# Two-layer transformer, first attention stage: the value mean behind the gate, the masking of queries behind the normalisation, small loads ahead of batch two

## The chip, the cores and the metric

One core of a Trainium2 chip runs the whole program, on its five engines: TensorE (PE in the profile, its weight loads PEld), VectorE (DVE), ScalarE (ACT), GpSimd (POOL) and SyncE (SP, which here only issues transfers). Each engine has its own instruction queue and works through it in order; engines wait for each other by semaphores. The metric is the time of one execution on the device in microseconds.

## The reference

Two transformer layers on x of 8 batches x 1024 rows x 256 features. The changed stage computes the second half of the first attention and the gate of the first mixture:

```python
V = proj(Wv, bv); K = proj(Wk, bk)
Q_reduce = jnp.take_along_axis(Q, top_idx[..., None], axis=2)      # 34 queries of each head
attn_scores = jnp.einsum('bhud,bhsd->bhus', Q_reduce, K) / scale
attn_probs = jax.nn.softmax(attn_scores, axis=-1)
context = jnp.einsum('bhus,bhsd->bhud', attn_probs, V)
V_mean = V.mean(axis=2, keepdims=True)
out = jnp.broadcast_to(V_mean, (batch, H, seq_len, HD))
out = out.at[b_idx, h_idx, top_idx].set(context)
...
x = x + (out @ Wo + bo)
...
logits = jnp.einsum('gsd,de->gse', _layernorm(x), gate)
probs = jax.nn.softmax(logits, axis=-1)
```

There are 16 heads of 16 features. Rows of a head that were not picked get the mean of the values; the 34 picked ones get their context.

## The kernel before, in words

The program is a sequence of blocks. `project_and_score` and `pick_queries` find the 34 queries of each head; `attend_and_gate` (line 610) is the stage that the change touches; then follow the shared and the expert feed-forward of layer one, and layer two. Between blocks all engines meet.

`attend_and_gate` runs three jobs for three batches side by side. In step p (p from 0 to 9) it does the attention of batch p (kinds K, V, M, B, S, T, C), the output projection and residual of batch p-1 (A, W, R), and the normalisation and gate of batch p-2 (N, X, G, P, H). The order on TensorE, ScalarE and VectorE is written out by hand in three strings (PE_ORDER, ACT_ORDER, DVE_ORDER, lines 627 to 630), a kind and a piece number for each entry; `units` repeats a string for each step and leaves out what has no batch. So steps 0 and 1 have no N, X and G, and steps 8 and 9 no K, V, M, Y and B. Step 3 is shown in the rows.

What the kinds mean, with the lines of the page:

- K0 to K3: keys, 24 matmuls of 512 columns (helper line 42, into d_sc with d_wks). ScalarE adds the bias and writes them twice, as f32 and f16 (line 976); GpSimd subtracts one from the other (`key_low`, line 757, two operations).
- V0 to V3: values, 12 matmuls of 256 columns each (line 42, with d_wvs); VectorE takes each off PSUM (line 1071). After V3, still within the same entry, VectorE sums the values over the rows (d_vsum, line 1077).
- M0: the mean, a matmul of d_vsum with ones (line 840), then scaled by ScalarE (d_vm, line 983) and written by SyncE to all rows of the batch (line 730). Scores S0 wait for it, because they use the same PSUM bank.
- Y0: `masked` (line 1063), six operations in which VectorE spreads the gathered queries d_qg over the heads' columns, into d_e. B0: their transposes on TensorE (line 852), which wait for Y0.
- N0 to N3: VectorE normalises the eight row tiles of a batch (line 1147), two in each entry. X0 to X3: TensorE transposes them (line 896, into d_pt); X0 waits for all of N0 to N3, X2 and X3 for ScalarE's copy of X0 and X1 (line 1019).
- G0: the gate's matmuls, 32 of 8 columns (line 936), which wait for the copies of X0 to X3. VectorE reads the result (lines 1154 and 1156).
- S, T, C: scores, transposes and context, six chunks; A and W: transposes of the attention output and its projection.

GpSimd does, in step p: `key_low(p)`; `add_bo(p-1)` (line 770, eight additions, x plus the bias of Wo); `add_b2(p-2)` (line 776, eight additions); the gather of the queries of batch p+1 (line 750, six indirect transfers), which waits for Y0 of batch p; and the scatter of the contexts (line 763).

SyncE issues the loads. At the head they are wk, wv, bk, bv_row, `load(0)` and `load(1)` (two tiles of 512 KB and six short index columns each), `load_x(0)` and `load_x(1)` (1 MB each), then wo, gate, bo_row and b2_row, which count on one semaphore, wo_in. TensorE waits for all four ahead of its first keys (line 941), GpSimd ahead of its loop (line 797).

Of the kernel before, what the change touches and what calls it, by code (L numbers as in the profile page):

```python
# [17 lines left out]
P = 128  # L18
B = 8
S = 1024  # L20
D = 256
# [58 lines left out]
def split_load_w(w):  # L80

    return w.rearrange("(c p) n -> p c n", p=P)
# [525 lines left out]
def attend_and_gate(nc, g):  # L608
# [15 lines left out]
    def units(order):  # L624

        return [(kind, p - LAG[kind], int(n)) for p in range(B + 2) for kind, n in order.split() if 0 <= p - LAG[kind] < B]
    PE_ORDER = units("K0 K1 K2 K3 V0 X0 V1 X1 V2 X2 V3 X3 M0 G0 B0 S0 A0 S1 A1 T0 S2 W0 C0 T1 S3 W1 C1 T2 A2 S4 C2 T3 A3 S5 C3 "
                     "T4 W2 C4 T5 W3 C5")
    ACT_ORDER = units("K0 K1 K2 K3 X0 X1 X2 X3 M0 B0 A0 S0 A1 S1 T0 P0 S2 T1 H0 S3 T2 A2 S4 T3 A3 S5 T4 H1 T5 R0")
    DVE_ORDER = units("N0 Y0 N1 N2 N3 V0 V1 V2 V3 G0 B0 S0 S1 T0 P1 S2 W0 C0 T1 S3 W1 C1 T2 S4 C2 T3 S5 C3 T4 W2 C4 T5 W3 R0 C5")  # L630
    with ExitStack() as ctx:
        sb = lambda n, s, d=F32: ctx.enter_context(nc.sbuf_tensor(n, s, d))
        wk, wv = sb("d_wk", [P, DC, D]), sb("d_wv", [P, DC, D])
# [17 lines left out]
        wo, gate = sb("e_wo", [P, DC, D]), sb("e_gate", [P, DC, E])  # L651
        bo_row, b2_row = sb("e_bo_row", [P, D]), sb("e_b2_row", [P, D])
# [17 lines left out]
        w_in, wo_in, ws_hi, ws_lo = (g.sem("d_" + n) for n in ("w_in", "wo_in", "ws_hi", "ws_lo"))  # L670
# [15 lines left out]
        with nc.allow_non_contiguous_dma(reason="bias columns and row numbers"), nc.Block() as block:  # L686
            @block.sync
            def _(sp):
                def load(b):
                    for i in range(2):  # L690
                        sp.dma_start(xs[b % 2][i][:], g.xs[b, i]).then_inc(x_in[b % 2], 16)
                    for n, (hf, h0, nh) in enumerate(CH):
                        r0 = (hf * HH + h0) * TOP
                        sp.dma_start(idx[b % 2][0:nh * TOP, n:n + 1], sel_b[b, r0:r0 + nh * TOP, :]).then_inc(x_in[b % 2], 16)

                def load_x(b):
                    sp.dma_start(x_[b % 2][:], x_b[b]).then_inc(xr_in[b % 2], 16)
                sp.dma_start(wk[:], split_load_w(g.Wk)).then_inc(w_in, 16)
                sp.dma_start(wv[:], split_load_w(g.Wv)).then_inc(w_in, 16)
                sp.dma_start(bk[:], g.bk.rearrange("(c p) -> p c", p=P)).then_inc(w_in, 16)  # L700
                sp.dma_start(bv_row[:], g.bv.rearrange("(a n) -> a n", a=1).to_broadcast([P, D])).then_inc(w_in, 16)
                load(0)
                load(1)
                load_x(0)
                load_x(1)
                sp.dma_start(wo[:], split_load_w(g.Wo)).then_inc(wo_in, 16)
                sp.dma_start(gate[:], split_load_w(g.gate)).then_inc(wo_in, 16)
                sp.dma_start(bo_row[:], g.bo.rearrange("(a n) -> a n", a=1).to_broadcast([P, D])).then_inc(wo_in, 16)
                sp.dma_start(b2_row[:], g.bs2.rearrange("(a n) -> a n", a=1).to_broadcast([P, D])).then_inc(wo_in, 16)
                for p in range(B + 2):  # L710
                    e, f = p - 1, p - 2
                    if 0 <= e < B:
                        sp.wait_ge(put, 16 * NCH * (e + 1))
                        if e >= 2:
                            sp.wait_ge(atp_ok, 4 * (e - 1))
                        sp.dma_start(a_[e % 2][:], attn[e]).then_inc(a_in[e % 2], 16)
                    if 1 <= p < B - 1:
                        sp.wait_ge(v_pj, 4 * p)
                        load(p + 1)
                    if 2 <= p < B:  # L720
                        sp.wait_ge(x1_ok, 4 * (p - 1))
                        load_x(p)
                    if f >= 0:
                        sp.wait_ge(xn_ok, f + 1)
                        sp.dma_start(tab[f][:, :, 0:D], xn[f % 2][:]).then_inc(xn_out[f % 2], 16)
                        sp.wait_ge(xb2_ok, f + 1)
                        sp.dma_start(x1_b[f], x1[f % 2][:]).then_inc(x1_out[f % 2], 16)
                    if p < B:
                        sp.wait_ge(vm_ok, p + 1)
                        sp.dma_start(attn[p], vm[:].unsqueeze(1).to_broadcast([P, ST, D])).then_inc(vm_out, 16)  # L730
                    if f >= 0:
                        sp.wait_ge(pr_ok, f + 1)
                        sp.dma_start(tab[f][:, :, D:D + E], pr[:]).then_inc(pr_out, 16)
                        sp.wait_ge(xs_lo, DC * f + DC)
                        for i in range(2):
                            sp.dma_start(g.xs1[f, i], xe[i][:]).then_inc(xs_out, 16)
                for u in range(2):
                    sp.wait_ge(xn_out[u], 16 * (B // 2))
                    sp.wait_ge(x1_out[u], 16 * (B // 2))
                sp.wait_ge(pr_out, 16 * B)  # L740
                sp.wait_ge(xs_out, 32 * B)

            @block.gpsimd
            def _(pool):
# [20 lines left out]
                            out_offset=bass.IndirectOffsetOnAxis(ap=idx[b % 2][0:ROWS[n], n:n + 1], axis=0)).then_inc(put, 16)  # L765

                def add_bo(e):
                    pool.wait_ge(xr_in[e % 2], 16 * (e // 2) + 16)
                    for c in range(ST):
                        last = pool.tensor_tensor(x_[e % 2][:, c, :], x_[e % 2][:, c, :], bo_row[:], ALU.add)  # L770
                    last.then_inc(xb_ok, 1)
# [22 lines left out]
                                       base=TOP - 1 - TOP * 3 * kk, pattern=[[TOP, HH]],  # L794
                                       channel_multiplier=-1).then_inc(mask3, 1)
                gather(0)
                pool.wait_ge(wo_in, 64)
                for p in range(B + 2):
                    e, f = p - 1, p - 2
                    if p < B:  # L800
# [16 lines left out]
            def _(pe):  # L817
# [90 lines left out]
                    turn_four(tp, a_[e % 2], n % 2, n // 2).then_inc(atp_ok, 1)  # L908

                def project(e, n):  # L910
                    if n % 2 == 0:
                        pe.wait_ge(at_ok, 4 * e + n + 2)
                    else:
                        pe.wait_ge(x1_ok, 4 * e + n)
                    for a in range(2):
                        c = 2 * n + a
                        for k in range(DC):
                            last = pe.matmul(pj[:, a, :], aT[:, k, P * c:P * c + P], wo[:, k, :], start=(k == 0), stop=(k == DC - 1))
                    last.then_inc(pj_ok, 1)
# [18 lines left out]
                    last.then_inc(gt_ok, 1)  # L938

                pe.wait_ge(ws_lo, 2)  # L940
                pe.wait_ge(wo_in, 64)
                for kind, b, n in PE_ORDER:
                    if kind == "K":
                        keys(b, n)
# [112 lines left out]
            def _(dve):  # L1057
# [117 lines left out]
                dve.wait_ge(mask3, 3)  # L1175
                for kind, b, n in DVE_ORDER:
                    if kind == "Y":
# [658 lines left out]
K2 = 2  # L1836
# [889 lines left out]
def two_layers(nc, ins, out):  # L2726

    with ExitStack() as ctx:
# [55 lines left out]
        nc.all_engine_barrier()  # L2784
        g.passed = sem("passed0")
        attend_and_gate(nc, g)
        shared_ffn_and_choice(nc, g)
        expert_ffn(nc, g)
# [33 lines left out]
```

## Time and profile before

| | |
|---|---|
| median of 3 runs | 3802.18 us (3785.9 to 3809.03) |
| the profiled execution | 3807.9 us |
| its span | 3806.1 us |
| PE busy in the span | 3158.9 us (83%) |
| DVE | 1877.4 us (49%) |
| ACT | 1398.1 us (37%) |
| POOL | 1174.5 us (31%) |
| attend_and_gate | from 653.0 us to about 1222 us of the span |
| TensorE's granted clock, whole span | 0.864 of full speed |

In a timeline a row merges neighbouring instructions of one engine and line; in brackets stands the engine's idle time before them and what ended it.

### The profile page before, as it was taken

The numbers are of one execution on the slowest core, as the hardware profiler recorded it, in microseconds if no ns is written. First come the engines' busy times: TensorE is split into PE (matmuls) and PEld (weight loads), VectorE is DVE, ScalarE is ACT, GpSimd is POOL, SyncE is SP. The second block draws the span as 40 slices with busy tenths as digits, with TensorE's granted clock in tenths as the row PEclk, the third lists the DMA queues.
The fourth block names the chain that finished last, engine by engine and source line by source line (L and its number), as shares of the span: only waits on it lengthen the run. The fifth ranks groups of instructions, "written<-read, shape, count | busy, mean of one in ns | idle before, by whom it ended". The sixth has DMA issues, their size and how long they took to land. (4 is left out here: it accounts for less than half of the span.)

```text
span 3806.1 us, 54936 instructions
## 1 busy us (share of the span) xinstructions
PE 3158.9 (83%) x17748; PEld 2060.1 (54%) x17749; DVE 1877.4 (49%) x4397; ACT 1398.1 (37%) x2204; POOL 1174.5 (31%) x1250
## 2 busy tenths in 40 slices
PE   4767775788885999979995878887369999999998
PEld 2323331567674666656664656665246656665565
DVE  5555658465653766445654555555642222222222
ACT  4555565333432443345542333333241111111111
POOL 5222110454643000035531110000014545554444
PEclk8565555898986999989997999998579999999999
DMA  7644351233424122144431111111215555555553
GB/s 180 127 85 93 75 87 33 73 123 103 135 91 134 56 67 67 51 113 95 99 62 39 56 39 40 33 33 34 78 47 139 143 136 137 140 138 130 155 145 80
DMA packets 297749, 351.24 MB, mean 92 GB/s; under 512 B 48443, under 2 KB 235901, under 8 KB 297597
## 3 DMA queue, kind: packets, MB, share of 16 engines
q1 hardware_dynamic: 225020, 272.56, 24.9%
q0 software_dynamic: 47616, 59.84, 9.4%
q10 hardware_dynamic: 24960, 16.84, 1.4%
q8 instruction: 91, 1.49, 0.2%
q14 instruction: 62, 0.50, 0.0%
HBM read 235.20 MB, written 118.07 MB: 93 GB/s over the span
## 5 line engine op out<-in xcount | busy, mean ns | idle before, releaser
L2632 PE MATMUL k_h<-k_w,k_xT 128*128 x1280 | 578.4, 595 | 0.7 <-DVE k_xT L2699 0.7
L2707 DVE TENSOR_TENSOR k_it<-k_h,k_sl 128x512 f32<-128x512 f32 x160 | 110.7, 692 | 628.5 <-ACT k_sl L2679 628.5
L520 DVE TENSOR_REDUCE m_all<-b_ring 128x4 f32<-128x1024 f32 x256 | 299.8, 1216 | 202.2 <-PE b_ring L374 202.2
L374 PE MATMUL b_ring<-b_ks,b_qs 48*128 48x256 f16 x2048 | 264.3, 391 | 145.2 <-ACT b_ring L465 127.3
L2719 POOL DMA_INDIRECT out_dram<-k_y,k_di x160 | 256.9, 1606 | 369.6 <-issue 196.1
L2632 PEld LDWEIGHTS k_h<-k_w,k_xT 128*128 128x128 f32 x1280 | 231.8, 191 | 232.2 <-issue 232.1
L2617 PE MATMUL k_yp<-k_wo,k_iT 128*128 x1280 | 311.3, 387 | 0.9 <-ACT k_iT L2671 0.9
L2679 ACT ACTIVATE k_sl<-k_h 128x512 f32<-128x512 f32 x160 | 95.7, 598 | 463.5 <-PE k_h L2632 463.5
L465 ACT ACTIVATE b_ring<-b_ring 128x1024 f32<-128x1024 f32 x256 | 252.3, 1009 | 33.2 <-PE b_ring L374 23.4
L374 PEld LDWEIGHTS b_ring<-b_ks,b_qs 48*128 48x128 f16 x2048 | 86.1, 113 | 319.3 <-ACT b_ring L465 230.6
L2617 PEld LDWEIGHTS k_yp<-k_wo,k_iT 128*128 128x128 f32 x1280 | 235.1, 194 | 28.8 <-issue 1.6
L1666 POOL DMA_INDIRECT g_tk<-tab,g_eidx x64 | 78.4, 1226 | 470.1 <-DVE g_b1u L1778 453.0
L2671 ACT COPY k_iT<-k_ip 128x512 f32<-128x512 f32 x160 | 93.8, 586 | 326.3 <-PE k_ip L2623 326.3
L42 PE MATMUL s_hp<-s_xs,s_w1s 128*128 128x512 f16 x768 | 187.4, 381 | 20.7 <-DVE s_w1s L1563 20.7
L2574 POOL DMA_INDIRECT k_xg<-xn,k_si x160 | 161.7, 1010 | 134.6 <-POOL k_si L2572 128.7
L1924 POOL TENSOR_TENSOR h_qs<-h_qkT,h_qs 128x512 f16<-128x512 f32 x32 | 37.0, 1156 | 486.3 <-ACT h_qs L2110 485.7
L42 PE MATMUL s_yp<-s_w2s,s_hs 128*128 128x256 f16 x1536 | 186.7, 273 | 0.0
L42 PE MATMUL g_hp<-g_xs,g_w1s 128*128 128x512 f16 x768 | 170.2, 382 | 6.5 <-DVE g_w2s L1791 6.5
L42 PEld LDWEIGHTS s_yp<-s_w2s,s_hs 128*128 128x128 f16 x1536 | 149.7, 98 | 40.5
L42 PE MATMUL g_yp<-g_w2s,g_hs 128*128 128x256 f16 x1536 | 170.3, 273 | 0.0
L1435 ACT ACTIVATE s_h<-s_hp,s_b 128x512 f32<-128x512 f32 x128 | 88.0, 687 | 214.1 <-PE s_hp L42 206.1
L2043 PE MATMUL h_z<-h_v,h_pT 128*128 128x256 f32 x576 | 147.5, 405 | 20.8 <-DVE h_pT L2286 19.5
(378 smaller groups left out, 6080.7 us busy)
## 6 DMA issues: line engine op xcount, KB each, us to landing
k_w<-in_L_ffn_w_dram SPq DMA_DIRECT2D x128, 512.0 KB, 4.8
k_wo<-in_L_ffn_wo_dram SPq DMA_DIRECT2D x64, 512.0 KB, 6.3
g_w<-in_L_ffn_W_dram SPq DMA_DIRECT2D x16, 1024.0 KB, 7.1
b_qs<-q SPq DMA_DIRECT2D x48, 256.0 KB, 12.0
a_xt<-in_L_attn_x_dram SPq DMA_DIRECT2D x8, 1024.0 KB, 6.5
xs<-a_xs SPq DMA_DIRECT2D x16, 512.0 KB, 4.7
q<-a_q SPq DMA_DIRECT2D x16, 512.0 KB, 3.7
q_rows<-a_qrow SPq DMA_DIRECT2D x8, 1024.0 KB, 4.4
```

The source lines that it names most:

```text
L42: ins = pe.matmul(out, left[i], right[j], start=first and r == 0, stop=last_ and r == len(parts) - 1)
L374: last = pe.matmul(out[:, par, UH * pair:UH * pair + UH], qs[u][rows, l0 + pair, P * c:P * c + P], ks[u][rows, l0 + pair, k0:k0 + UH], sta ...
L465: act.activation(flat(src), flat(src), ACT.Relu).then_inc(relu_ok, 1)
L520: dve.tensor_reduce(g.m_all[:, c, h0:h0 + 4].rearrange("p (i a) -> p a i", a=2), ring[i % RING][:].rearrange("p a (i t) -> p a i t", i=2), ...
L2043: last = pe.matmul(z[:, 0:D], pT[:, c, :], v_[:, c, :], start=(c == 0), stop=(c == n))
L2574: pool.indirect_dma_start(out=xg[u][:], out_offset=None, in_=g.xn3, in_offset=bass.IndirectOffsetOnAxis(ap=si[u][:], axis=0)).then_inc(x_i ...
L2617: last = pe.matmul(yp[u % 2][:], iT[:, k, :], wo[:, place, k, :], start=(k == 0), stop=(k == MC - 1))
L2632: last = pe.matmul(h[u % 2][:, m, :], xT[u % 2][:, k, :], w01[:, place, m, k, :], start=(k == 0), stop=(k == DC - 1))
L2671: act.copy(iT[:].rearrange("p a b -> p (a b)"), ip[:].rearrange("p a b -> p (a b)")).then_inc(iT_ok, 1)
L2679: act.activation(sl[:], h[u % 2][:, 0, :], ACT.Silu).then_inc(sl_ok, 1)
L2707: dve.tensor_tensor(it[u % 2][:], h[u % 2][:, 1, :], sl[:], ALU.mult).then_inc(it_ok, 1)
L2719: pool.indirect_dma_start(out=g.out, in_=y[:], in_offset=None, compute_op=ALU.add, out_offset=bass.IndirectOffsetOnAxis(ap=di[:], axis=0), ...
```

## The change

Four edits, all in `attend_and_gate`; no instruction that computes is added or removed.

1. On TensorE the last two pieces change places: X3 comes ahead of V3, and the gate G0 ahead of the mean M0.
2. On VectorE the masking of queries Y0 moves from between N0 and N1 to between V2 and V3.
3. On SyncE the four small loads (bo_row, b2_row, wo, gate) are issued between the loads of batch 0 and batch 1.
4. The waits for these loads move: on TensorE from ahead of everything to ahead of the first projection (step 1), on GpSimd from ahead of the loop to ahead of add_bo of step 1.

```diff
--- before.py
+++ after.py
@@ -624,10 +624,10 @@
     def units(order):
 
         return [(kind, p - LAG[kind], int(n)) for p in range(B + 2) for kind, n in order.split() if 0 <= p - LAG[kind] < B]
-    PE_ORDER = units("K0 K1 K2 K3 V0 X0 V1 X1 V2 X2 V3 X3 M0 G0 B0 S0 A0 S1 A1 T0 S2 W0 C0 T1 S3 W1 C1 T2 A2 S4 C2 T3 A3 S5 C3 "
+    PE_ORDER = units("K0 K1 K2 K3 V0 X0 V1 X1 V2 X2 X3 V3 G0 M0 B0 S0 A0 S1 A1 T0 S2 W0 C0 T1 S3 W1 C1 T2 A2 S4 C2 T3 A3 S5 C3 "
                      "T4 W2 C4 T5 W3 C5")
     ACT_ORDER = units("K0 K1 K2 K3 X0 X1 X2 X3 M0 B0 A0 S0 A1 S1 T0 P0 S2 T1 H0 S3 T2 A2 S4 T3 A3 S5 T4 H1 T5 R0")
-    DVE_ORDER = units("N0 Y0 N1 N2 N3 V0 V1 V2 V3 G0 B0 S0 S1 T0 P1 S2 W0 C0 T1 S3 W1 C1 T2 S4 C2 T3 S5 C3 T4 W2 C4 T5 W3 R0 C5")
+    DVE_ORDER = units("N0 N1 N2 N3 V0 V1 V2 Y0 V3 G0 B0 S0 S1 T0 P1 S2 W0 C0 T1 S3 W1 C1 T2 S4 C2 T3 S5 C3 T4 W2 C4 T5 W3 R0 C5")
     with ExitStack() as ctx:
         sb = lambda n, s, d=F32: ctx.enter_context(nc.sbuf_tensor(n, s, d))
         wk, wv = sb("d_wk", [P, DC, D]), sb("d_wv", [P, DC, D])
@@ -700,13 +700,13 @@
                 sp.dma_start(bk[:], g.bk.rearrange("(c p) -> p c", p=P)).then_inc(w_in, 16)
                 sp.dma_start(bv_row[:], g.bv.rearrange("(a n) -> a n", a=1).to_broadcast([P, D])).then_inc(w_in, 16)
                 load(0)
+                sp.dma_start(bo_row[:], g.bo.rearrange("(a n) -> a n", a=1).to_broadcast([P, D])).then_inc(wo_in, 16)
+                sp.dma_start(b2_row[:], g.bs2.rearrange("(a n) -> a n", a=1).to_broadcast([P, D])).then_inc(wo_in, 16)
+                sp.dma_start(wo[:], split_load_w(g.Wo)).then_inc(wo_in, 16)
+                sp.dma_start(gate[:], split_load_w(g.gate)).then_inc(wo_in, 16)
                 load(1)
                 load_x(0)
                 load_x(1)
-                sp.dma_start(wo[:], split_load_w(g.Wo)).then_inc(wo_in, 16)
-                sp.dma_start(gate[:], split_load_w(g.gate)).then_inc(wo_in, 16)
-                sp.dma_start(bo_row[:], g.bo.rearrange("(a n) -> a n", a=1).to_broadcast([P, D])).then_inc(wo_in, 16)
-                sp.dma_start(b2_row[:], g.bs2.rearrange("(a n) -> a n", a=1).to_broadcast([P, D])).then_inc(wo_in, 16)
                 for p in range(B + 2):
                     e, f = p - 1, p - 2
                     if 0 <= e < B:
@@ -765,6 +765,8 @@
                             out_offset=bass.IndirectOffsetOnAxis(ap=idx[b % 2][0:ROWS[n], n:n + 1], axis=0)).then_inc(put, 16)
 
                 def add_bo(e):
+                    if e == 0:
+                        pool.wait_ge(wo_in, 64)
                     pool.wait_ge(xr_in[e % 2], 16 * (e // 2) + 16)
                     for c in range(ST):
                         last = pool.tensor_tensor(x_[e % 2][:, c, :], x_[e % 2][:, c, :], bo_row[:], ALU.add)
@@ -794,7 +796,6 @@
                                        base=TOP - 1 - TOP * 3 * kk, pattern=[[TOP, HH]],
                                        channel_multiplier=-1).then_inc(mask3, 1)
                 gather(0)
-                pool.wait_ge(wo_in, 64)
                 for p in range(B + 2):
                     e, f = p - 1, p - 2
                     if p < B:
@@ -908,6 +909,8 @@
                     turn_four(tp, a_[e % 2], n % 2, n // 2).then_inc(atp_ok, 1)
 
                 def project(e, n):
+                    if e == 0 and n == 0:
+                        pe.wait_ge(wo_in, 64)
                     if n % 2 == 0:
                         pe.wait_ge(at_ok, 4 * e + n + 2)
                     else:
@@ -938,7 +941,6 @@
                     last.then_inc(gt_ok, 1)
 
                 pe.wait_ge(ws_lo, 2)
-                pe.wait_ge(wo_in, 64)
                 for kind, b, n in PE_ORDER:
                     if kind == "K":
                         keys(b, n)
```

On TensorE, in step 2, around the gate. Before: the last two value units with X3 between the halves, then the mean and the gate.

```order
L896 MATMUL d_pt<-ident,e_xn 128x128 x4
L42 MATMUL d_sc<-d_wvs,d_xs_0 128x256 x2
L42 MATMUL d_sc<-d_wvs,d_xs_1 128x256
...
L896 MATMUL d_pt<-ident,e_xn 128x128 x4
L840 MATMUL d_sc<-d_vsum,ones 128x256
L936 MATMUL e_tp<-e_gate,e_xnT 128x8 x16
L852 MATMUL d_pt<-ident,d_e 128x102 x2
```

And now, the same place (a line number of before is one to three higher here):

```order
L897 MATMUL d_pt<-ident,e_xn 128x128 x8
L42 MATMUL d_sc<-d_wvs,d_xs_0 128x256 x2
L42 MATMUL d_sc<-d_wvs,d_xs_1 128x256
...
L939 MATMUL e_tp<-e_gate,e_xnT 128x8 x16
L841 MATMUL d_sc<-d_vsum,ones 128x256
L853 MATMUL d_pt<-ident,d_e 128x102 x2
```

X2 and X3 stand together ahead of V3, and the gate's matmuls stand between V3 and the mean; the queries' transposes (d_e) follow the mean directly.

On VectorE, in step 2, from the normalisation to the gate's first reduction. Before:

```order
L1147 TENSOR_SCALAR e_xn<-e_x_0,e_mv,e_rstd 128x256 x2
L1063 TENSOR_TENSOR d_e<-d_qg,d_mask 102x128 x2
L1063 TENSOR_TENSOR d_e<-d_qg,d_mask 68x128
...
L1147 TENSOR_SCALAR e_xn<-e_x_0,e_mv,e_rstd 128x256 x6
L1071 SCALAR_TENSOR_TENSOR d_v<-d_sc,d_bv_row 128x512 x4
L1077 TENSOR_REDUCE d_vsum<-d_v 128x256
L1154 TENSOR_REDUCE e_mx<-e_tp 128x8
```

And now:

```order
L1149 TENSOR_SCALAR e_xn<-e_x_0,e_mv,e_rstd 128x256 x8
L1073 SCALAR_TENSOR_TENSOR d_v<-d_sc,d_bv_row 128x512 x3
L1065 TENSOR_TENSOR d_e<-d_qg,d_mask 102x128 x2
L1065 TENSOR_TENSOR d_e<-d_qg,d_mask 68x128
...
L1073 SCALAR_TENSOR_TENSOR d_v<-d_sc,d_bv_row 128x512
L1079 TENSOR_REDUCE d_vsum<-d_v 128x256
L1156 TENSOR_REDUCE e_mx<-e_tp 128x8
```

The eight normalisations stand together, and the six maskings stand ahead of the fourth take-off of values and the sum.

## Rows read from the trace of the kernel before

**Rows 1.** Stretches: window, length, busy us (count) by engine, granted clock, transfers.

```profile
653.00:676.60 23.60, 0.00 (x0) 0.00 (x0) 1.65 (x4) 1.15 (x2) 7.68 (x13) 0.50 0.82 230
773.50:837.70 64.20, 56.28 (x358) 45.97 (x357) 37.22 (x93) 25.14 (x45) 33.77 (x31) 0.87 0.34 105
837.70:900.10 62.40, 54.06 (x358) 44.63 (x357) 37.21 (x93) 25.14 (x45) 34.88 (x32) 0.89 0.40 120
858.00:864.40 6.40, 6.40 (x32) 6.40 (x32) 0.00 (x0) 0.39 (x1) 5.30 (x7) 0.50 0.60 192
```

**Rows 2.** Timeline, TensorE, step 3: start us, length us, engine, line, operation, tiles, count.

```profile
837.72 5.34 PE L42 MATMUL d_sc<-d_xs,d_wks 128*128 128x512 f16 x24
842.90 1.47 PE L42 MATMUL d_sc<-d_wvs,d_xs 128*128 128x256 f16 x12
846.84 0.66 PE L896 MATMUL d_pt<-ident,e_xn 128*128 128x128 f32 x4 [2.46 <-DVE e_xn L1147]
...
848.64 0.60 PE L896 MATMUL d_pt<-ident,e_xn 128*128 128x128 f32 x4
849.08 1.47 PE L42 MATMUL d_sc<-d_wvs,d_xs 128*128 128x256 f16 x12
850.39 0.60 PE L896 MATMUL d_pt<-ident,e_xn 128*128 128x128 f32 x4
...
856.77 1.22 PE L840 MATMUL d_sc<-d_vsum,ones 128*128 128x256 f32 x2 [4.03 <-DVE d_vsum L1077]
857.78 6.83 PE L936 MATMUL e_tp<-e_gate,e_xnT 128*128 128x8 f32 x32
864.47 1.15 PE L852 MATMUL d_pt<-ident,d_e 102*128 102x102 f32 x6
```

**Rows 3.** Timeline, TensorE, step 4: its second value unit.

```profile
909.74 2.24 PE L42 MATMUL d_sc<-d_wvs,d_xs 128*128 128x256 f16 x12
```

**Rows 4.** Timeline, VectorE, step 3.

```profile
841.63 3.22 DVE L1063 TENSOR_TENSOR d_e<-d_qg,d_mask 102x128 f32<-102x128 f32 x6
844.78 2.01 DVE L1147 TENSOR_SCALAR e_xn<-e_x,e_mv,e_rstd 128x256 f32<-128x256 f32 x6
...
853.06 3.65 DVE L1077 TENSOR_REDUCE d_vsum<-d_v 128x256 f32<-128x2048 f32 x1
```

**Rows 5.** Timeline, GpSimd, step 3.

```profile
841.87 2.23 POOL L757 TENSOR_TENSOR d_ks<-d_kT,d_ks 128x1024 f16<-128x1024 f32 x1 [0.57 <-ACT d_ks L976]
844.45 4.33 POOL L757 TENSOR_TENSOR d_ks<-d_kT,d_ks 128x1024 f16<-128x1024 f32 x1 [0.35 <-ACT d_ks L976]
848.75 5.50 POOL L770 TENSOR_TENSOR e_xin<-e_xin,e_bo_row 128x256 f32<-128x256 f32 x8
```

**Rows 6.** Timeline, several engines, head of the stage and step 0.

```profile
663.55 1.13 POOL L750 DMA_INDIRECT d_qg<-q_rows,d_idx  x1 [9.32 <-DMA d_idx<-sel_rows]
...
676.25 1.29 DVE L1063 TENSOR_TENSOR d_e<-d_qg,d_mask 102x128 f32<-102x128 f32 x6 [13.65 <-DMA d_qg<-q_rows,d_idx]
676.64 7.77 PE L42 MATMUL d_sc<-d_xs,d_wks 128*128 128x512 f16 x24 [47.93 <-DMA e_b_row<-in_L_ffn_bs_dram]
...
684.25 5.40 PE L42 MATMUL d_sc<-d_wvs,d_xs 128*128 128x256 f16 x48
...
694.07 1.22 PE L840 MATMUL d_sc<-d_vsum,ones 128*128 128x256 f32 x2 [4.41 <-DVE d_vsum L1077]
```

**Rows 7.** Timeline, VectorE and GpSimd, step 1.

```profile
724.25 1.30 DVE L1063 TENSOR_TENSOR d_e<-d_qg,d_mask 102x128 f32<-102x128 f32 x6
...
732.13 5.50 POOL L770 TENSOR_TENSOR e_xin<-e_xin,e_bo_row 128x256 f32<-128x256 f32 x8
...
733.94 0.69 DVE L1071 SCALAR_TENSOR_TENSOR d_v<-d_sc,d_bv_row 128x512 f32<-128x512 f32 x1 [0.62 <-PE d_sc L42]
```

**Rows 8.** Timeline, VectorE and GpSimd, step 8.

```profile
1155.88 5.94 DVE L1147 TENSOR_SCALAR e_xn<-e_x,e_mv,e_rstd 128x256 f32<-128x256 f32 x8
1156.55 5.85 POOL L770 TENSOR_TENSOR e_xin<-e_xin,e_bo_row 128x256 f32<-128x256 f32 x8
```

## What I expect of the change, and why

> **What bounds the kernel now.** I looked first for the stretch that the change touches. A step of the merged attention stage takes 64.2 us (step 2) or 62.4 us (step 3) [rows 1]; steps 4 and 6 are as step 2, steps 5 and 7 as step 3. TensorE is busy 54 of 62.4 us there, VectorE 37, GpSimd 35, ScalarE 25, so no engine but TensorE is near its limit, and the question is where TensorE waits. The timeline of TensorE in step 3 [rows 2] shows two waits. X0 (transposes of the normalised rows, line 896) idles 2.46 us for VectorE's normalisation. The mean M0 (line 840) idles 4.03 us for the sum over the values. Only behind M0 stands G0, the gates' 32 matmuls of 8 columns, 6.83 us (857.78 to 864.61), and the queries B0 begin at 864.47. G0 needs nothing of the mean. From B0 on, scores, softmax and context of the step follow as one chain, so the step is as long as the time from K0 (837.72) to B0 (26.75 us) plus a rest that the change leaves alone (35.7 us to the end of the step).
>
> On VectorE [rows 4] the masking of queries Y0 stands inside the normalisation: 3.22 us for six operations. In step 1, without a GpSimd operation beside it, the same six take 1.30 us [rows 7]; here one of them stands behind GpSimd's key subtraction [rows 5]. Then come six normalisations (2.01 us, 0.33 each), and, after the last value product, the sum over values, 3.65 us.
>
> At the stage's head nothing runs on TensorE until 676.64, released by the last of the small loads (b2_row); the clock granted there is 0.50 and the transfer engines are 0.82 busy [rows 1, 6]. GpSimd's gather, which waits for the first batch alone, was released at 663.55 [rows 6].
>
> **Part 1, order of TensorE and of VectorE in steps 2 to 7.** In the numbers of step 3:
> - Y0 leaves the normalisation. Its rows end about 3.2 us earlier, near 843.6. V0 starts at 842.90, and one unit of values keeps TensorE 1.31 us, one of transposes 0.44 us (X1 to V2 to X2 [rows 2]). So X0 starts at 844.2, bound by V0 now, and the wait of 2.46 us is gone.
> - X0 V1 X1 V2 X2 X3 V3 take 4 x 0.44 + 3 x 1.31 = 5.7 us from there: G0 starts at 849.9 instead of 857.78. At its present 6.83 us it ends by 856.7.
> - V2's result is there at about 847.9, is taken off by 848.6, and Y0 follows. Where is GpSimd? The two key subtractions are 2.1 us each when alone (2.23 with 0.1 of waiting); the second took 4.33 because VectorE's operations held it off until 846.8 [rows 5]. With the normalisation over at 843.6 I place them at 843.6 to 847.9, and add_bo (eight additions, 5.50 us) at 847.9 to 853.4. Y0 falls wholly beside add_bo.
> - What Y0 costs there the trace does not show. Lower bound: 1.30 us, nothing beside it [rows 7]. Upper: as in step 8, where eight normalisations ran beside add_bo: 5.94 us for the eight, about one for each GpSimd addition, at 5.85 / 8 = 0.73 us [rows 8]; six make 4.4 us. I take 4.4, since that row has the same GpSimd loop as neighbour. Y0 then ends at 853.0, V3 is taken off by 853.7, the sum ends 3.65 later, 857.4.
> - M0 starts at 857.4 (before: 856.77), but B0 follows it after 1.0 us, at 858.4 instead of 864.47: **6.1 us** gained in steps 3, 5 and 7. G0 is hidden under Y0 and the sum, even at its slow 6.83 us. If that cover went, the end of G0 would set M0.
> - Steps 2, 4 and 6 lose another 1.7 us of the 1.8 by which they are longer [rows 1]: after the idle 2.46 us a value unit there took 2.24 us instead of 1.47 [rows 3]. TensorE works through from K0 to G0 now, so I expect the short form: **7.8 us** each.
> - Sum: 3 x 6.1 + 3 x 7.8 = 41.7 us. Steps 8 and 9 have no values and keep their order.
>
> The rule that speaks against this part is in the Trainium skill, SBUF — State Buffer, section "Who interferes with whom" and the list ahead of it: VectorE operations with two SBUF inputs and GpSimd operations that read SBUF take one port pair in turn, each holding it for a whole instruction. The measured row is that of normalisations, which have one input; the rule says the masking (two inputs) is no better off, thus 4.4 us by the rule. By the row of Y0 beside one key subtraction (3.22 us with 1.9 of waiting for one operation, the others unhindered) a wait for one 0.73 us addition would make 2.0 us, and the sum some 14 us larger. No run here shows Y0 beside add_bo yet.
>
> **Part 2, Y0 in step 1.** There is no normalisation to free, and Y0 ran free before the values came. Now V3 is held up: it was taken off at 733.94 [rows 7]; V2 is off at about 733.3, add_bo runs 732.13 to 737.63, so Y0 takes 1.3 to 4.4 us and V3 follows at 734.6 to 737.7. **Loss 3.8 us** (between 0.7 and 3.8). In step 0 the same order costs nothing extra beyond part 3.
>
> **Part 3, the head.** Without the wait for the four small loads, keys start when the first batch is in, 663.6 as the gather did. Keys and values took 13.0 us (676.64 to 684.25 + 5.40) [rows 6], so V3 is done at 676.6. Y0 needs the gathered queries, which landed at 676.25; the bytes queued beside that gather are the same in either order, so I leave it there. Y0 ends at 677.5, V3 is off by 678.2, the sum by 681.9, M0 at 682.0 instead of 694.07: **12.1 us gained**. The four DMAs now stand ahead of batch one's ten on SyncE's queue; these are some 2 us later and feed the gather of batch one and step 1's keys, over 10 us away. GpSimd's wait moves to add_bo of step 1, when the loads are long in. Each later gather waits for Y0 of the step before it in the order; Y0 ends near 853.0, and the gather stands behind add_bo and add_b2 on its queue, past 853.4.
>
> **What stays.** GpSimd has 27 us of slack in a step [rows 1]. The write of the mean goes out at the same time in a step as now, since SyncE waits for add_b2 ahead of it. A further 0 to 3 us may come from the stretch behind B0, which now comes 1 us behind M0; I take 1.
>
> **Sum.** 41.7 - 3.8 + 12.1 + 1 = 51 us. The profiled execution took 3807.9 us (span 3806.1), 5.7 above the median of 3802.18; as a difference I take 51 from the median: **3751 us**, 1.3% less.
>
> **Rivals.**
> 1. *Y0 slips between the additions* (20%). It costs 1.3 to 2 us. For: five of its six operations passed unhindered beside the key subtraction [rows 4, 5]. M0 could be up to 3.1 us earlier in seven steps, 22 us; but with G0 at 6.83 us M0 waits for 856.7, and only 0.7 remains. 3729 to 3745 us.
> 2. *The key subtraction cuts into the normalisation* (17%). GpSimd asks at 841.87 [rows 5], in the middle of it. If it gets in, the normalisation ends 2.1 us later, X0 starts at 845.8, 1.6 later, and Y0 with it; but add_bo ends at 853.4 as before, so Y0's last operations run free and it ends about 1 us later, in six steps. 3757 us.
> 3. *VectorE gets nothing until add_bo and add_b2 are both through* (8%). add_b2 is another eight such additions, to 858.9; Y0 ends at 860.2, M0 starts at 864.6, B0 at 865.6: 1.1 us lost in steps 3, 5 and 7, 0.6 gained in the others, 5 lost in step 1. Gain 12.1 - 5 - 3.3 + 1.8 = 5.6 us, 3797 us. Against it: in step 8 VectorE got in after each addition [rows 8].
> 4. *The head gives nothing* (7%), because the gathered rows land later with keys running early, or the sum waits on them: 3763 us.
> 5. *Slower: TensorE's clock* (3%). The new order still has G0 and then a short wait ahead of B0. During G0 the granted clock was 0.50, 1.2 GHz, though TensorE was busy all the time, behind its idle 4.03 us [rows 1, 2]. If it stayed there through the 35.7 us behind B0, which now run largely at 2.4 GHz (step 3 has a mean of 0.89), up to 35 us a step would be lost. It decides from 8 us a step on (51 gained over six steps); 15 us a step make 3840 us. Against it: the clock comes back now after a longer stretch of the same kind.
>
> **Chances.** The forecast 45%, rivals as above. The likeliest case alone lies between 3743 and 3762. The range over the cases, with rivals 3 and 5 left out and some us for the spread of medians (3785.9 to 3809.03 before): 3727 to 3775. Faster by over 1% (below 3764, about what a measurement of this kernel can tell from no change): forecast, rivals 1 and 2 and half of 4, less a few for spread, 0.83. Within 1%: 0.14. Slower: 0.03.
>
> **What would show it.** In the changed kernel's profile: keys at about 664; the wait of line 896's X0 in steps 2 to 7 gone, all six of one length (near 56.3 us); G0 ahead of M0, M0 still waiting for the sum over values, at 19.7 us after K0, B0 one us behind. Y0's six operations near 4.4 us in steps 1 to 7, 1.3 in step 0. I am wrong in size if Y0 is near 1.5 or the normalisation carries an operation of 2.2 us; wrong in mechanism if B0 is not one us behind M0, or the stretch from B0 to the next K0 grows beyond 36 us.

## The result, and the profile after

The changed kernel takes 3781.36 us (median of 20 runs, 3752.23 to 3795.47) against 3803.08 us (20 runs, 3771.53 to 3811.4) before; the ratio is 0.9941, 95% interval 0.9918 to 0.9963. That is 0.6% or 22 us less where 51 us were forecast, and 3781 lies above the range, which ended at 3775. The sign was right, the size was not.

The page of the changed kernel, the span and the busy times; the granted clock is 0.869 over the span and was 0.864:

```profile
span 3784.7 us, 54937 instructions
PE 3146.9 (83%) x17748; PEld 2043.0 (54%) x17749; DVE 1903.8 (50%) x4397; ACT 1395.9 (37%) x2204; POOL 1165.4 (31%) x1250
PEclk8565555889896999999997999998589999999999
```

VectorE is busy 1903.8 us, 26 us more than before (1877.4 us), though it has the same 4397 instructions. So some of them grew. The measure that I use from here on is the **stage**: the time from the first load of wk to the first instruction of the next block, in the profiled execution. It was 569.2 us (653.0 to 1222.2 in the trace of before) and is 542.4 us (653.56 to 1195.91): 26.9 us less. Before the stage the two executions differ by 0.6 us, behind it the changed kernel takes 4.9 us more (2588.8 against 2583.9 us), so the gain and what is missing of it are both in this stage. In the profiled executions of e4 to e7 below, the blocks ahead of the stage end 19 to 23 us earlier than in the others, though their code is the same; stages are therefore compared, and not whole profiled executions.

The stretches of steps 2 and 3 and of pieces of step 3; the columns are those of [rows 1]:

```profile
765.40:825.70 60.30, 51.91 (x359) 42.05 (x357) 41.65 (x93) 25.01 (x45) 32.24 (x31) 0.92 0.36 111
825.70:886.90 61.20, 53.29 (x358) 42.91 (x356) 41.19 (x93) 25.01 (x45) 33.28 (x32) 0.89 0.40 123
831.00:836.20 5.20, 1.35 (x13) 0.96 (x11) 5.20 (x6) 1.31 (x3) 4.77 (x5) 0.91 0.84 257
836.20:843.00 6.80, 6.80 (x36) 5.51 (x37) 1.44 (x3) 1.17 (x2) 6.80 (x11) 0.57 1.05 337
```

Steps 2 and 3 last 60.3 and 61.2 us; 56.3 were forecast, from 64.2 and 62.4 us [rows 1]. VectorE is busy 41.2 us in step 3, where it was 37.2. The timeline of TensorE in step 3, which answers to [rows 2]; this step begins at 825.70:

```profile
825.70 5.34 PE L42 MATMUL d_sc<-d_xs,d_wks 128*128 128x512 f16 x24
...
836.20 1.12 PE L897 MATMUL d_pt<-ident,e_xn 128*128 128x128 f32 x4 [3.85 <-DVE e_xn L1149]
837.11 2.77 PE L42 MATMUL d_sc<-d_wvs,d_xs 128*128 128x256 f16 x12
...
840.52 2.24 PE L42 MATMUL d_sc<-d_wvs,d_xs 128*128 128x256 f16 x12
...
843.47 1.47 PE L42 MATMUL d_sc<-d_wvs,d_xs 128*128 128x256 f16 x12
844.78 3.64 PE L939 MATMUL e_tp<-e_gate,e_xnT 128*128 128x8 f32 x32
850.63 1.22 PE L841 MATMUL d_sc<-d_vsum,ones 128*128 128x256 f32 x2 [2.22 <-DVE d_vsum L1079]
851.65 1.11 PE L853 MATMUL d_pt<-ident,d_e 102*128 102x102 f32 x6
```

What the forecast said of the order came about: the gate (L939) runs in 3.64 us ahead of the mean (L841), under the sum over values, and the queries (L853) follow the mean by 1.0 us. But X0 (the first row of L897) does not start 6.5 us after K0. It starts at 10.5 us, later than the 9.1 us of before, and TensorE now idles 3.85 us for it, not 2.46. Behind this idle time the granted clock is 0.57 (836.2 to 843.0), and the value units take 2.77 and 2.24 us instead of 1.47. So V3 begins 17.8 us after K0 (10.9 forecast) and the queries 25.95 us after it (20.7 forecast, 26.75 before).

VectorE and GpSimd in the same step, which answer to [rows 4, 5]:

```profile
828.62 7.52 DVE L1149 TENSOR_SCALAR e_xn<-e_x,e_mv,e_rstd 128x256 f32<-128x256 f32 x8
...
843.41 2.91 DVE L1065 TENSOR_TENSOR d_e<-d_qg,d_mask 102x128 f32<-102x128 f32 x6
...
846.96 3.62 DVE L1079 TENSOR_REDUCE d_vsum<-d_v 128x256 f32<-128x2048 f32 x1
```

```profile
829.84 2.15 POOL L757 TENSOR_TENSOR d_ks<-d_kT,d_ks 128x1024 f16<-128x1024 f32 x1 [0.57 <-ACT d_ks L978]
832.42 2.12 POOL L757 TENSOR_TENSOR d_ks<-d_kT,d_ks 128x1024 f16<-128x1024 f32 x1 [0.43 <-ACT d_ks L978]
834.50 5.64 POOL L772 TENSOR_TENSOR e_xin<-e_xin,e_bo_row 128x256 f32<-128x256 f32 x8
840.10 6.07 POOL L778 TENSOR_TENSOR e_x<-e_x,e_b_row 128x256 f32<-128x256 f32 x8
```

The eight normalisations (L1149) take 7.52 us, in one unbroken run of VectorE. Before, they took 1.06 us (two of them, the row below) and 2.01 us (six, [rows 4]):

```profile
840.65 1.06 DVE L1147 TENSOR_SCALAR e_xn<-e_x,e_mv,e_rstd 128x256 f32<-128x256 f32 x2
```

In their 7.52 us lie the two key subtractions of GpSimd, 2.15 and 2.12 us, and the first additions. One by one, the eight take 0.74, 0.39, 0.40, 2.22, 0.40, 2.30, 0.81 and 0.81 us: two of them stand behind a key subtraction and two behind an addition. That GpSimd does its subtractions at full speed here is the other half of the picture: the second one took 4.33 us before [rows 5]; it started at 844.45, and it ended 2.0 us behind the last of the six normalisations, as if it had waited for all of them. The masking (L1065) takes 2.91 us.

### The profile page after: what moved, and what is told of

It reads as the page before. It is cut to its first block and busy times, and to the rows that moved or that the text cites. A ratio compares the mean times of both kernels' runs of the same rounds, so it can differ in the third digit from the quotient of the medians.

```text
span 3784.7 us, 54937 instructions
## 1 busy us (share of the span) xinstructions
PE 3146.9 (83%) x17748; PEld 2043.0 (54%) x17749; DVE 1903.8 (50%) x4397; ACT 1395.9 (37%) x2204; POOL 1165.4 (31%) x1250
```

## The experiments

**The theory (A).** VectorE and GpSimd cannot both work when the one runs a normalisation and the other a subtraction or an addition; they take turns, one instruction each. An instruction *asks* at the start that the profile gives it; if the other engine has the turn, its length contains the wait. In the kernel before, the masking stood where the first subtraction asked, and VectorE's run from there on kept the second one out. The change put eight bare normalisations there, and both subtractions got in. **Rivals:** that the gate ahead of the mean brings less than thought; that the masking or the normalisations are slow for their place, the transfers or VectorE's own work; that the head gives its gain back later.

The results side by side. Stage: of the one profiled execution of each kernel. Median and ratio: whole kernel, against the kernel before. Queries: B0 after K0, in step 3. A line number differs by up to two from kernel to kernel; the tile names tell which line is meant.

| kernel | stage us | less than before | queries after K0 | median us | ratio (95% interval) |
|---|---|---|---|---|---|
| before | 569.2 | | 26.75 | 3802 to 3803 | |
| changed | 542.4 | 26.9 | 25.95 | 3781.4 | 0.9941 (0.9918 to 0.9963) |
| e1_head | 558.6 | 10.6 | 26.75 | 3790.5 | 0.9971 (0.9936 to 1.0005) |
| e2_gate | 531.7 | 37.5 | 22.04 | 3762.5 | 0.9916 (0.9888 to 0.9944) |
| e3_late_keys | 510.5 | 58.8 | 19.05 | 3740.7 | 0.9849 (0.9787 to 0.9910) |
| e4_mask_back | 525.5 | 43.7 | 22.23 | 3761.2 | 0.9901 (0.9869 to 0.9932) |
| e5_mask_first | 553.2 | 16.0 | 26.23 | 3781.1 | 0.9951 (0.9929 to 0.9972) |
| e6_first_late | 501.9 | 67.3 | 18.32 | 3729.2 | 0.9813 (0.9786 to 0.9840) |
| e7_no_adds | 522.6 | 46.6 | 22.74 | one run, 3738.1 | |
| e8_mask_middle | 542.7 | 26.5 | 25.21 | one run, 3776.5 | |

How well a stage repeats is seen from before and e1_head, which have the same orders: their steps 2 to 6 agree to 0.02 us in the two profiled executions. The medians of whole kernels are less sharp: e5 lies 11 us above the changed kernel by stage and level with it by median, and e1's interval includes 1.

**e1_head: the head alone.** The changed kernel with both orders put back.

```diff
-    PE_ORDER = units("... V2 X2 X3 V3 G0 M0 B0 ...
+    PE_ORDER = units("... V2 X2 V3 X3 M0 G0 B0 ...
-    DVE_ORDER = units("N0 N1 N2 N3 V0 V1 V2 Y0 V3 G0 ...
+    DVE_ORDER = units("N0 Y0 N1 N2 N3 V0 V1 V2 V3 G0 ...
```

> The kernel before with the head alone changed: the four small loads ahead of batch one, and their waits moved to where they are used; the orders of TensorE and VectorE are those of before. The stage (from the first load of wk to the first instruction of the next block) took 569.2 us before and 542.3 us in the changed kernel. Both theories give the head its 11.5 us, as the mean of step 0 came that much earlier in the changed kernel: stage 557 to 559 us, steps 2 to 7 of 62 and 64 us as before, about 0.3% off the whole time. If the head gave its gain back later, the stage would stay near 569.

Measured: stage 558.6 us, 10.6 less, within the expected band. Steps 2 to 6 last 64.19, 62.41, 64.17, 62.28 and 64.17 us, as before. The keys of step 0 start at 662.84:

```profile
662.84 7.62 PE L42 MATMUL d_sc<-d_xs,d_wks 128*128 128x512 f16 x24 [34.58 <-DMA d_idx<-sel_rows]
...
675.90 1.30 DVE L1065 TENSOR_TENSOR d_e<-d_qg,d_mask 102x128 f32<-102x128 f32 x6 [14.56 <-DMA d_qg<-q_rows,d_idx]
...
679.63 3.59 DVE L1079 TENSOR_REDUCE d_vsum<-d_v 128x256 f32<-128x2048 f32 x1
...
683.28 1.22 PE L841 MATMUL d_sc<-d_vsum,ones 128*128 128x256 f32 x2 [7.58 <-DVE d_vsum L1079]
```

VectorE idles 14.56 us for the gathered queries, which still land at 675.9; the masking, the take-offs and the sum over values stand in a row behind them, and the sum ends the head, as forecast. What limits the head now is the landing of the queries. The head is right in mechanism and nearly in size by its stage; by the medians alone (0.9936 to 1.0005) its gain is not shown.

**e2_gate: the gate ahead of the mean, alone.** The kernel before, with two entries of one string exchanged.

```diff
-    PE_ORDER = units("... V2 X2 V3 X3 M0 G0 B0 ...
+    PE_ORDER = units("... V2 X2 V3 X3 G0 M0 B0 ...
```

> The kernel before with one edit: on TensorE the gate stands ahead of the mean; V3 and X3, the masking and the head stay. Theory A (the gate hides under the sum over values, and what the change lost, it lost on VectorE's side): the queries B0 begin 20.5 to 23.7 us after K0 in step 3, where they began 26.75 us after it, and the stage is 532 to 551 us. Theory B (little is hidden, since the gate's matmuls run at the low clock and are as long as the wait): B0 stays within 1.5 us of 26.75 and the stage is over 560 us.

Measured: stage 531.7 us, 0.3 us below theory A's band, and the queries begin 22.04 us after K0 in step 3, within theirs. TensorE in step 3, which begins at 830.33:

```profile
846.02 5.50 PE L936 MATMUL e_tp<-e_gate,e_xnT 128*128 128x8 f32 x32 [0.68 <-ACT e_xnT L1019]
851.37 1.20 PE L840 MATMUL d_sc<-d_vsum,ones 128*128 128x256 f32 x2
852.36 1.11 PE L852 MATMUL d_pt<-ident,d_e 102*128 102x102 f32 x6
```

The mean follows the gate without a wait. This one exchange brings 37.5 us of stage, more than the whole change: the gate was the right thing to hide.

**e3_late_keys: the changed kernel, with GpSimd's key subtractions after the normalisation.** Nothing is left out; GpSimd alone starts later.

```diff
                     if p < B:
+                        if f >= 0:
+                            pool.wait_ge(xn_ok, f + 1)
                         key_low(p)
```

> The changed kernel, and GpSimd starts a step's two key subtractions only when the normalisation of that step is done. Theory A (the eight normalisations grew from 2.7 to 7.5 us in a step because each key subtraction, 2.1 us, holds VectorE off, and then the additions do): they take 2.7 to 3.1 us again, X0 follows V0 without a wait at 6.5 us after K0, TensorE's values run at full clock, B0 begins about 19.3 us after K0, and the stage is 500 to 512 us. Rival (they are slow for what VectorE does itself in the new order, or for the transfers at that time): they stay over 5 us and the stage stays at 540 us or above, since GpSimd is only made later.

Measured: as theory A has it, nearly to the tenth. Step 3 begins at 819.90:

```profile
822.84 2.99 DVE L1151 TENSOR_SCALAR e_xn<-e_x,e_mv,e_rstd 128x256 f32<-128x256 f32 x8
...
825.92 4.22 POOL L757 TENSOR_TENSOR d_ks<-d_kT,d_ks 128x1024 f16<-128x1024 f32 x2 [2.44 <-DVE e_xn L1151]
...
826.39 0.60 PE L899 MATMUL d_pt<-ident,e_xn 128*128 128x128 f32 x4
...
830.10 6.12 POOL L772 TENSOR_TENSOR e_xin<-e_xin,e_bo_row 128x256 f32<-128x256 f32 x8
...
830.69 2.89 DVE L1067 TENSOR_TENSOR d_e<-d_qg,d_mask 102x128 f32<-102x128 f32 x6
...
832.07 3.71 PE L941 MATMUL e_tp<-e_gate,e_xnT 128*128 128x8 f32 x32
...
837.94 1.22 PE L843 MATMUL d_sc<-d_vsum,ones 128*128 128x256 f32 x2 [2.17 <-DVE d_vsum L1081]
...
838.95 1.11 PE L855 MATMUL d_pt<-ident,d_e 102*128 102x102 f32 x6
```

```profile
819.90:832.10 12.20, 12.20 (x92) 8.83 (x89) 9.05 (x32) 7.42 (x13) 8.36 (x7) 1.00 0.68 234
```

The normalisations (L1151) take 2.99 us, X0 starts 6.49 us after K0, without a wait, the granted clock is 1.00 from K0 to the gate, and the queries begin 19.05 us after K0. Steps 2 to 6 all last 54.8 us. A wait more on GpSimd took 31.9 us off the stage of the changed kernel. It goes against the rival that the normalisations are slow for VectorE's own order or for the transfers: the order is the same here, and so are the transfers in the first 12.2 us of the step (234 GB/s, 233 in the changed kernel).

**e4_mask_back: the changed kernel without its change of VectorE's order.**

```diff
-    DVE_ORDER = units("N0 N1 N2 N3 V0 V1 V2 Y0 V3 G0 ...
+    DVE_ORDER = units("N0 Y0 N1 N2 N3 V0 V1 V2 V3 G0 ...
```

> The changed kernel with VectorE's order put back: the masking between N0 and N1, not between V2 and V3. Theory A: the masking shields the normalisations from GpSimd there, so the normalisation ends 9.1 us after K0 as before, the sum over values follows the fourth value unit without the masking in between, and B0 begins 20.4 to 22.6 us after K0: stage 508 to 522 us, better than the changed kernel. Rival (the masking's new place is part of the gain): stage above 542 us.

Measured: stage 525.5 us, 3.5 above the expected band, and 16.8 less than the changed kernel. X0 is back at 9.13 us after K0 and the queries begin 22.23 us after it (step 3, which begins at 798.88):

```profile
808.01 0.66 PE L897 MATMUL d_pt<-ident,e_xn 128*128 128x128 f32 x4 [2.48 <-DVE e_xn L1149]
...
821.11 1.11 PE L853 MATMUL d_pt<-ident,d_e 102*128 102x102 f32 x6
```

So moving the masking, which the prediction counted among the gains, costs 17 us as it was done. X3 ahead of V3 was not tried by itself: e1 and e2 together make 48.1 us, e4, which has that exchange too, 43.7, so it is not shown to bring anything. The queries lie within their band, near its late end, because TensorE's idle 2.48 us ahead of X0 stays and the value units behind it took 2.20 and 2.04 us in step 3. The miss lies behind the queries: from those of step 7 to the end of the stage this kernel takes 103.6 us, where the changed kernel takes 101.1, and some 1.4 us more come from the steps before. That last stretch differs from kernel to kernel (101 to 106 us), and why is not shown.

**e6_first_late: the masking first, and the key subtractions late.** The changed kernel with e3's wait and one more exchange; it is meant to beat both kernels.

```diff
-    DVE_ORDER = units("N0 N1 N2 N3 V0 V1 V2 Y0 V3 G0 ...
+    DVE_ORDER = units("Y0 N0 N1 N2 N3 V0 V1 V2 V3 G0 ...
```

> The changed kernel with the masking ahead of the normalisation on VectorE and the key subtractions waiting for the normalisation on GpSimd. With only the second edit the stage took 510.5 us, B0 began 19.05 us after K0, and the masking still took 2.9 us in turns with GpSimd's additions, in front of the sum over values. Theory A (turns with GpSimd are what the masking and the normalisation lose): masking 1.3 us and normalisation 2.7 to 3 us, X0 at about 6.95 us after K0, B0 at 18.2 to 18.5, step 1 back at 50.2 us, stage 503 to 505 us, whole kernel 1.5 to 2.1% under the kernel before. Rival (the sum over values and not the masking ahead of it sets B0, or the masking costs the same wherever it stands): B0 stays at 19 and the stage at 509 to 511 us.

Measured: stage 501.9 us, 1.1 below the expected band, the queries 18.32 us after K0 and step 1 50.47 us, both as expected, and the whole kernel at 0.9813 of the time before (0.9786 to 0.9840), 3729.2 us. Step 3 begins at 796.10:

```profile
798.21 1.31 DVE L1067 TENSOR_TENSOR d_e<-d_qg,d_mask 102x128 f32<-102x128 f32 x6
...
800.27 2.67 DVE L1151 TENSOR_SCALAR e_xn<-e_x,e_mv,e_rstd 128x256 f32<-128x256 f32 x8
...
803.00 0.66 PE L899 MATMUL d_pt<-ident,e_xn 128*128 128x128 f32 x4 [0.24 <-DVE e_xn L1151]
...
808.73 3.64 PE L941 MATMUL e_tp<-e_gate,e_xnT 128*128 128x8 f32 x32
...
809.65 3.70 DVE L1081 TENSOR_REDUCE d_vsum<-d_v 128x256 f32<-128x2048 f32 x1
...
813.41 1.22 PE L843 MATMUL d_sc<-d_vsum,ones 128*128 128x256 f32 x2 [1.04 <-DVE d_vsum L1081]
```

The masking takes 1.31 us, since no subtraction or addition of GpSimd runs there, and the normalisation behind it 2.67 us; X0 starts 6.9 us after K0, 0.4 later than in e3, and the sum over values then follows V3 at once. It ends some 1.0 us after the gate: TensorE waits 1.04 us for the mean, where it waited 4.03 us before.

**e5_mask_first: the same order of VectorE, and GpSimd as in the changed kernel.** Against the changed kernel:

```diff
-    DVE_ORDER = units("N0 N1 N2 N3 V0 V1 V2 Y0 V3 G0 ...
+    DVE_ORDER = units("Y0 N0 N1 N2 N3 V0 V1 V2 V3 G0 ...
```

> The changed kernel with the masking ahead of the normalisation on VectorE, and nothing changed on GpSimd, so that the first key subtraction asks at 4.14 us after K0, as the masking ends. Theory A1 (a GpSimd operation that asks while maskings run is held off for the rest of VectorE's unbroken run, as the second key subtraction was in the kernel before): the normalisation ends about 7 us after K0, B0 at 18.3 to 19.5, stage 503 to 511 us. Theory A2 (it gets in between two normalisations whenever it asks, as in the changed kernel): one or two of them take 2.2 us, the normalisation ends 9 to 11.5 us after K0, B0 at 20.5 to 23, stage 515 to 530 us.

Measured: neither band; stage 553.2 us. By stage it is the worst of the new orders, by median it is level with the changed kernel. Theory A accounts for it, but only now that the rows are known:

```profile
807.43 1.31 DVE L1065 TENSOR_TENSOR d_e<-d_qg,d_mask 102x128 f32<-102x128 f32 x6
...
809.49 8.48 DVE L1149 TENSOR_SCALAR e_xn<-e_x,e_mv,e_rstd 128x256 f32<-128x256 f32 x8
```

```profile
809.47 2.12 POOL L757 TENSOR_TENSOR d_ks<-d_kT,d_ks 128x1024 f16<-128x1024 f32 x1 [0.57 <-ACT d_ks L978]
812.05 2.12 POOL L757 TENSOR_TENSOR d_ks<-d_kT,d_ks 128x1024 f16<-128x1024 f32 x1 [0.46 <-ACT d_ks L978]
814.13 5.78 POOL L772 TENSOR_TENSOR e_xin<-e_xin,e_bo_row 128x256 f32<-128x256 f32 x8
```

The first subtraction asks at 809.47, the first normalisation 0.02 us later. Two normalisations take 2.25 and 2.33 us, five 0.81 and one 0.40: 8.48 us for the eight. I had counted the subtractions and left out the additions behind them, the same slip as in rival 2 of the prediction. This order differs from that of e6 by the wait on GpSimd alone, which is worth 51 us of stage.

**e7_no_adds: the changed kernel with both series of additions cut short** (one addition of 128 columns instead of eight of 256, in add_bo and in add_b2; the two biases are so left out of most of the output). The cut in add_bo; that in add_b2 is of the same form:

```diff
-                    for c in range(ST):
-                        last = pool.tensor_tensor(x_[e % 2][:, c, :], x_[e % 2][:, c, :], bo_row[:], ALU.add)
+                    last = pool.tensor_tensor(x_[e % 2][:, 0, 0:128], x_[e % 2][:, 0, 0:128], bo_row[:, 0:128], ALU.add)
```

> The changed kernel with both series of eight GpSimd additions (bias of Wo, bias of the shared feed-forward) cut to one addition of 128 columns each, so these biases are left out of most of the output; it measures what the additions cost VectorE. Theory A: the masking takes 1.3 us in steps 1 to 7 (2.9 to 3.0 before the cut), the last two normalisations lose their turns of 0.8 us and take 0.4, but two still carry a key subtraction of 2.1 us, so the normalisation takes about 6.7 us and X0 starts near 9.7 us after K0; stage 525 to 538 us. Rival (the masking is slow for its place, not for GpSimd): masking still 2.9 us.

Measured, in a single run: stage 522.6 us, 2.4 below the band; the rest as theory A says, with X0 9.83 us after K0.

```profile
805.17 6.84 DVE L1147 TENSOR_SCALAR e_xn<-e_x,e_mv,e_rstd 128x256 f32<-128x256 f32 x8
...
817.98 1.29 DVE L1063 TENSOR_TENSOR d_e<-d_qg,d_mask 102x128 f32<-102x128 f32 x6
```

The masking takes 1.29 us at its new place, in step 1 too (2.91 and 3.05 us with the additions), and the normalisation 6.84 us, with the two subtractions still in it. So the masking is not slow for its place; the additions beside it made it so.

**e8_mask_middle: the masking between N1 and N2.** It asks whether maskings keep GpSimd out of what follows them.

```diff
-    DVE_ORDER = units("N0 N1 N2 N3 V0 V1 V2 Y0 V3 G0 ...
+    DVE_ORDER = units("N0 N1 Y0 N2 N3 V0 V1 V2 V3 G0 ...
```

> The changed kernel with the masking between N1 and N2 on VectorE. It asks whether maskings shield what follows them from a GpSimd operation that asks while they run. The first key subtraction asks 4.14 us after K0, among the first four normalisations, and holds one up for 2.2 us; so the maskings run from about 6.5 us on, and the second subtraction asks at 6.72, among them. Shield: it is held off until VectorE's run is over, takes over 4 us, and the normalisation ends 9 to 9.7 us after K0; stage 520 to 530 us. No shield: one masking takes 2.2 us, the remaining normalisations go in turns with the additions, and the normalisation ends 11 to 13 us after K0; stage above 535 us.

Measured, in a single run: a mixed outcome. The stage, 542.7 us, lies in the range named for no shield; the normalisation ends 10.9 us after K0, between the two ranges. Step 3 begins at 824.38:

```profile
827.32 3.51 DVE L1149 TENSOR_SCALAR e_xn<-e_x,e_mv,e_rstd 128x256 f32<-128x256 f32 x4
830.75 3.23 DVE L1065 TENSOR_TENSOR d_e<-d_qg,d_mask 102x128 f32<-102x128 f32 x6
833.91 1.37 DVE L1149 TENSOR_SCALAR e_xn<-e_x,e_mv,e_rstd 128x256 f32<-128x256 f32 x4
```

```profile
828.53 2.15 POOL L757 TENSOR_TENSOR d_ks<-d_kT,d_ks 128x1024 f16<-128x1024 f32 x1 [0.56 <-ACT d_ks L978]
831.11 2.12 POOL L757 TENSOR_TENSOR d_ks<-d_kT,d_ks 128x1024 f16<-128x1024 f32 x1 [0.43 <-ACT d_ks L978]
833.19 7.46 POOL L772 TENSOR_TENSOR e_xin<-e_xin,e_bo_row 128x256 f32<-128x256 f32 x8
```

The second subtraction got in, after two maskings (the third took 2.22 us), as without a shield. But then the first addition, which asked at 833.19, had to wait until about 835.1 (it took 2.68 us instead of 0.72): three maskings and four normalisations (1.37 us, 0.4 each) went by in front of it, and add_bo took 7.46 us. So normalisations can pass a waiting operation of GpSimd when maskings stand ahead of them, as they did in the kernel before, and theory A's strict turns do not hold for an operation that asks while maskings run. In the changed kernel an addition that asked just as late, behind the third masking (845.00), waited for two maskings alone (1.18 us instead of 0.72) and then held off the sixth. What decides between the two is open.

## Why the prediction failed, point by point

- **The masking leaves the normalisation: wrong, and the step that failed.** "Its rows end about 3.2 us earlier, near 843.6", and of the key subtractions "with the normalisation over at 843.6 I place them at 843.6 to 847.9". This took for granted that GpSimd would wait for VectorE, because the trace of before showed the second subtraction held off until VectorE was done. What held it off went with the masking. Measured: normalisation 7.5 us where 3.0 were forecast, X0 at 10.5 us after K0 instead of 6.5, slower value units behind the longer idle time. The prediction's own sign of this, a normalisation that carries an operation of 2.2 us, was there twice (2.22 and 2.30 us). e3, which makes the assumption true by a wait, gives what the step had forecast and more: 19.05 us to the queries, 20.7 forecast. Its 31.9 us of stage are about the shortfall in steps 2 to 7 (28.6 us).
- **Rival 2** was this mechanism, and was priced far too low: one subtraction in the normalisation, X0 at 845.8 (8.1 us after K0) and 1 us a step. Both subtractions came in and two additions with them: X0 was 4.0 us late, and the clock behind the idle time cost 2.1 us more by the two value units (2.77 and 2.24 us against 1.47) and 0.9 by the transposes. V3 so begins 6.9 us late; the masking, shorter than forecast, gives 1.5 back, and the queries begin 5.2 us later in step 3 than forecast. [rows 8] had shown the turns, eight normalisations with eight additions; I used them for the masking alone.
- **The masking beside the additions:** 4.4 us forecast in turns, 2.91 measured. Three of the six waited for an addition and three passed, so one wait for each, as I had it, was too much. This was the term for which the prediction drew on the Trainium skill (SBUF — State Buffer, "Who interferes with whom"). The trace agrees that maskings and additions hold each other off (0.81 us against 0.28, and 1.29 us for all six without the additions). The same section names `tensor_scalar`, the operation of the normalisations, among those that can take the pair of ports that VectorE shares with GpSimd; I had read it for the masking alone, and with [rows 8] it spoke against the step that failed. In step 3 the additions beside the masking were add_b2's, not add_bo's, since TensorE was late.
- **Steps 2, 4 and 6 lose another 1.7 us:** wrong, for the same cause. TensorE does not work through from K0 to the gate, as it idles 3.85 us ahead of X0 in step 3; steps 2 to 6 last 60.31, 61.22, 61.40, 60.31 and 60.97 us. With e3's wait they are all 54.8.
- **The gate hides under the sum over values: right.** At its place it takes 3.64 us in step 3 (up to 4.54 in step 5), not the 6.83 assumed as the upper end, and e2 shows 37.5 us for it alone.
- **Step 1:** 3.8 us forecast, between 0.7 and 3.8; measured 2.5 (from 50.23 to 52.71 us).
- **The head:** 12.1 us forecast, 11.5 to the mean of step 0 in the changed kernel, 10.6 in e1's stage. The gathered queries land at 677.56 in the changed kernel, not at 676.25.
- **Behind the queries:** 0 to 3 us over all steps, taken as 1. The rest of a step went from 35.7 to 35.3 us in step 3, and from step 7's K0 to the stage's end 131.5 us became 126.3, of which 1.5 lie ahead of the queries. What lies behind the queries of step 7 gained some 3.6 us that I had not counted and cannot explain.

The sum, by the traces: head and steps 0 and 1 together 8.7 us (8.3 forecast), steps 2 to 7 ahead of the queries 13.1 us (41.7 forecast), the rest 5.1 (1 forecast).

## What to carry to other kernels

A trace shows what a wait was in the old order; when an instruction is taken out of a row, ask who had been kept out by it, above all between VectorE and GpSimd, whose durations in a profile contain the time in which they wait for each other. Where two engines hold each other off, a semaphore can keep them apart: one wait on the engine with slack, GpSimd here, was worth 32 us of stage, more than the change itself. And a change of several parts is worth taking apart even when it gains: here the gate ahead of the mean and the head brought the gain, the move of the masking gave 17 us back, and X3 ahead of V3 was never tried alone.

## What the runs showed of the hardware that I had not expected

- Normalisations (one SBUF input, f32) with no masking right ahead of them alternate with GpSimd's operations once both have work waiting (the changed kernel, e5): 0.4 us becomes 0.81 beside additions of 0.77 and 2.2 to 2.3 beside subtractions of 2.12 to 2.15.
- Maskings (two SBUF inputs) alternate only in part. Beside subtractions the third of the six waited (2.2 us); beside additions, as a rule, the second, third and sixth, in some steps the first too (0.8 us each). The fourth and fifth passed in 0.28 us each, in most steps with an addition waiting (1.17 us instead of 0.72). In e8 one addition waited 2.0 us for seven of VectorE's operations.
- The first normalisation takes 0.74 us beside the issue of an indirect transfer on GpSimd (1.09 us), where its followers take 0.40, and it ends 0.09 us behind the issue, in steps 2 to 7 of all eight kernels in which the two lie side by side. That fits an issue that holds it off; no run took the issue away from there and left the rest. In e6, where the issue falls beside the maskings, none of the six took over 0.30 us and the first normalisation took 0.41.
- Taking off values from PSUM (0.67 to 0.69 us) was not slowed by any GpSimd operation beside it, and the sum over values hardly (3.59 us in step 0, where no addition runs, at most 3.72 us elsewhere).
